# Four sums over head rows, from 128x128 products to 64x64 products in array quarters, in the delta rule of a decoder

## The chip, the core and the metric

The kernel is one launch on one core of a Trainium2 chip: a whole decoder forward pass in f32. The metric is the device time of the launch in microseconds, the median of the runs. The core has TensorE (PE; its weight loads are listed as PEld), VectorE (DVE), ScalarE (ACT), GpSimd (POOL) and SyncE (SP), each with its own instruction stream; they meet in semaphores. TensorE works at 1.2 or 2.4 GHz, and the profile gives the granted share of the higher one.

## What is computed

The pass has several layers. The change is in one of them, a gated delta rule over 64 sequences (B) of 64 positions (T), 8 heads (H) of 64 channels (dk). Cut to what matters:

```python
q = q / (norm(q, axis=-1) + 1e-06)          # per head, over 64 channels
k = k / (norm(k, axis=-1) + 1e-06)
def step(s, qt, kt, vt, at, bt):            # once per position
    spike = ...                             # 0 or 1 per channel
    alpha = sigmoid(at + asp * spike)
    beta = sigmoid(bt[..., None] + sum(spike * bsp, -1, keepdims=True))
    s = s * alpha[..., None]
    pred = einsum('bhk,bhkv->bhv', kt, s)
    s = s + (beta * kt)[..., None] * (vt - pred)[:, :, None, :]
    return s, einsum('bhk,bhkv->bhv', qt, s)
y = y * rsqrt(mean(y * y, axis=-1, keepdims=True) + 1e-6) * head_norm_w
```

The four sums in question run over the 64 channels of a head: the squares of the keys (length of k), the squares of the queries (length of q), the products of key and query at one position (the diagonal of the score matrix), and the squares of the output (the head norm).

## The kernel before, in words

Function delta_rule works in 32 tiles of 128 tokens (two sequences). Channels lie on partitions: two heads share the 128 partitions, so four pairs of heads (DP = 4) and two sequences give HB = 8 blocks of 64 columns, 512 columns in all. The recurrence is solved by levels: for each of six levels of doubling block size TensorE forms triangular parts and inverts them (G and its transpose GT), as 64x64 products that each use one quarter of the 128x128 array. `stay` issues a product for the upper and one for the lower half of the partitions whose output stays on the same half; `cross` issues two whose output lands on the other half. All four quarters are busy where a `cross` alternates with a `stay`. HALVES are the two halves of 64 partitions.

The order is written by hand. Each engine runs front(0), then 32 halves: half(w_, x, y) finishes tile w_ (outputs, head norm, projection), works on the levels of tile x, and starts tile y. A step on TensorE opens with waits on semaphores and issues all its products; they execute in program order. In half the steps of TensorE are z_and_level(0), project_gates, read_v, g_and_gt(0), beta_sums, project_kq, z_and_level(1), corrected, g_and_gt(1), count, project_kq, z_and_level(2), solve, g_and_gt(2), outputs, norms, z_and_level(3), values, head_norm, g_and_gt(3), level_zero, diagonal, z_and_level(4), project_out, g_and_gt(4).

What the change touches, by lines of the profile:
- norms (L1863 to 1866): four products with the squares of the keys as weights and 32 columns of head_sum (a 128x128 matrix of ones inside each head), then the 512-column sum of the queries' squares with head_sum as weights.
- diagonal (L1883): a 512-column sum of the pairs key x query. head_norm (L1976): the same with ysq, the squared output plus q_eps, and head_mean = head_sum/64.
- ScalarE: square (L2070) squares keys and queries in one instruction; log_norms, exp_norms make the lengths; log_queries (L2090) and query_eps (L2095, L2099) make q_eps; log_y and inverse_y (L2123, L2128) the head norm's factor; keep_z(l) (L2105) copies a product of each level.
- VectorE: strengths (L2318 to 2333) turns lengths and e_beta into the strength of each key and crosses lengths and strengths to the other half; normalise_y (L2427).
- GpSimd: scale(l) (L2194), pair (L2211) for the pairs, floor_y (L2217), begin_g (L2224), begin_gt (L2234).

## Time and profile before

| what | value |
|---|---|
| runs | 2264.51, 2269.36, 2286.98 us; median 2269.36 |
| the profiled execution | 2269.79 us, its span 2268.0 us |
| mean granted clock | 0.954 |
| PE busy | 2008.5 us (89%) |
| DVE, ACT, POOL busy | 1494.7, 1108.4, 683.0 us |
| instructions in the span | 93291 |

The span is what lies between the core's first and last instruction. Busy time of an engine is the union of its instructions; for TensorE matmuls are pipelined and their ends modelled, so a busy TensorE need not be at its peak. Starts are reliable. An idle time is given with what ended it; "issue" means that the engine waited for nothing else that the profile shows. Packets of the queue q8 carry TensorE's instructions or those of the other engines from memory, not data. The delta rule takes the stretch from about 1005 to 1895 us.

### The profile page before, as it was taken

The page shows a single profiled execution, that of the slowest core. Times are in us where ns is not written, and L with a number is a line of the kernel's source. Part 1 is how long each engine was busy: PE and PEld are TensorE (multiplying, and loading weights), DVE is VectorE, ACT ScalarE, POOL GpSimd, SP SyncE. Part 2 cuts the span into 40 slices and gives each one's busy share as a digit, 9 for nine tenths or more (in the row PEclk, how much of TensorE's full clock was granted, in tenths as well). Part 3 has the DMA queues.
Part 4 walks back from the last instruction along what each step waited for, and adds up shares of the span by engine and source line. Part 5 has one row for each costly group of instructions (what it writes and reads, how often), then busy time and mean ns, then how long its engine had stood idle before and what let it go on. Part 6 is the DMA issues. An engine that isn't in the chain of part 4 may idle for free. (4 is left out here: it accounts for less than half of the span.)

```text
span 2268.0 us, 93291 instructions
## 1 busy us (share of the span) xinstructions
PE 2008.5 (89%) x41611; PEld 1429.6 (63%) x41611; DVE 1494.7 (66%) x3186; ACT 1108.4 (49%) x1913; POOL 683.0 (30%) x731
## 2 busy tenths in 40 slices
PE   4999997799877697979999999999999997988997
PEld 2666665555535584237888888788888873456446
DVE  7999984466567735777777777777777774354114
ACT  1334445466576665664455444554444543244324
POOL 5766661122132101213333333333333332001000
PEclk8999999899989999989999999999999998996999
DMA  3000000000000001000000000000000001002001
GB/s 95 3 3 3 3 3 2 6 0 0 1 3 12 0 2 32 0 1 4 4 5 4 4 4 4 5 4 4 4 4 4 4 5 52 0 1 75 1 0 38
DMA packets 34551, 22.78 MB, mean 10 GB/s; under 512 B 14857, under 2 KB 30161, under 8 KB 34194
## 3 DMA queue, kind: packets, MB, share of 16 engines
q1 hardware_dynamic: 34194, 17.38, 2.9%
q8 instruction: 303, 4.96, 0.9%
q14 instruction: 54, 0.44, 0.1%
HBM read 15.27 MB, written 2.10 MB: 8 GB/s over the span
## 5 line engine op out<-in xcount | busy, mean ns | idle before, releaser
L1798 PEld LDWEIGHTS psum<-dr_kq,dr_kSq 64*64 64x64 f32 x6144 | 198.4, 135 | 65.5 <-issue 55.3
L1798 PE MATMUL psum<-dr_kq,dr_kSq 64*64 64x64 f32 x6144 | 224.7, 222 | 7.6 <-POOL dr_G L2224 2.5
L2105 ACT ACTIVATE dr_Y<-psum 128x256 f32<-128x256 f32 x160 | 62.9, 393 | 313.7 <-PE psum L1804 312.7
L1798 PE MATMUL psum<-dr_GT,dr_Y 64*64 64x32 f32 x5120 | 186.8, 221 | 7.1 <-issue 6.5
L1804 PE MATMUL psum<-dr_G,dr_CT 64*64 64x32 f32 x5120 | 185.9, 222 | 1.5 <-issue 1.4
L1798 PEld LDWEIGHTS psum<-dr_GT,dr_Y 64*64 64x64 f32 x5120 | 165.9, 135 | 14.2 <-issue 9.7
L1804 PEld LDWEIGHTS psum<-dr_G,dr_CT 64*64 64x64 f32 x5120 | 166.7, 135 | 2.6 <-issue 2.5
L2194 POOL TENSOR_TENSOR dr_kSq<-dr_kSq,dr_decay 128x256 f32<-128x256 f32 x128 | 99.1, 775 | 210.5 <-PE psum L1798 207.5
L1804 PE MATMUL psum<-dr_Y,dr_GT 64*64 64x32 f32 x4096 | 147.0, 219 | 13.1 <-issue 11.3
L1804 PEld LDWEIGHTS psum<-dr_Y,dr_GT 64*64 64x64 f32 x4096 | 134.7, 135 | 37.4 <-issue 34.4
L2395 DVE COPY_PREDICATED dr_PT<-dr_level_masks,psum 128x256 f32<-128x256 uint32 x192 | 102.5, 534 | 84.2 <-PE psum L1798 81.2
L2385 DVE TENSOR_TENSOR dr_CT<-psum,dr_minus_masks 128x256 f32<-128x256 f32 x192 | 78.4, 422 | 82.6 <-PE psum L1798 82.6
L2370 DVE TENSOR_TENSOR dr_kq<-dr_kq,dr_decay 128x512 f32<-128x512 f32 x128 | 114.1, 892 | 0.1
L547 ACT ACTIVATE attn_probsT<-psum 128x1024 f32<-128x1024 f32 x32 | 32.8, 1024 | 160.6 <-PE psum L379 160.6
L517 POOL TENSOR_TENSOR attn_probs<-attn_exp,attn_row_inv 128x1024 f32<-128x1024 f32 x32 | 61.0, 1905 | 110.7 <-DVE attn_row_inv L481 110.7
L510 POOL TENSOR_TENSOR attn_q<-attn_by_cos,attn_by_sin 128x512 f32<-128x512 f32 x64 | 80.2, 1274 | 12.6 <-DVE attn_by_sin L450 12.1
L2217 POOL TENSOR_TENSOR dr_ysq<-dr_ysq,dr_q_eps 128x512 f32<-128x512 f32 x32 | 40.5, 1266 | 136.1 <-ACT dr_ysq L2118 136.1
L510 POOL TENSOR_TENSOR attn_k<-attn_by_cos,attn_by_sin 128x512 f32<-128x512 f32 x64 | 80.0, 1273 | 1.6 <-DVE attn_by_sin L450 1.2
L3004 DVE COPY topk_outs<-psum 128x512 f32<-128x512 f32 x16 | 11.0, 690 | 99.9 <-PE psum L2894 99.9
L2413 DVE TENSOR_TENSOR dr_GT<-dr_GT,psum 128x256 f32<-128x256 f32 x160 | 66.3, 414 | 15.7 <-PE psum L1798 15.7
L2202 POOL TENSOR_TENSOR dr_push<-dr_spikes_t,dr_alpha_spike 128x512 f32<-128x512 bf16 x32 | 37.9, 1184 | 118.1 <-ACT dr_spikes_t L2053 118.1
L399 PE MATMUL psum<-attn_heads,attn_woT 128*128 128x128 f32 x512 | 64.9, 281 | 6.9 <-ACT attn_heads L556 6.9
(389 smaller groups left out, 5523.4 us busy)
## 6 DMA issues: line engine op xcount, KB each, us to landing
topk_w<-in_L_ffn_w_dram SPq DMA_DIRECT2D x16, 256.0 KB, 5.3
attn_w_x_rows<-in_x_dram SPq DMA_DIRECT2D x4, 512.0 KB, 5.4
out_dram<-store_rows SPq DMA_DIRECT2D x4, 512.0 KB, 3.6
dout_w<-in_L_attn_Wff_dram SPq DMA_DIRECT2D x3, 256.0 KB, 2.9
attn_w_rows<-in_L_attn_Wq_dram SPq DMA_DIRECT2D x1, 256.0 KB, 5.4
attn_w_rows<-in_L_attn_Wk_dram SPq DMA_DIRECT2D x1, 256.0 KB, 4.8
attn_w_rows<-in_L_attn_Wv_dram SPq DMA_DIRECT2D x1, 256.0 KB, 4.2
attn_w_rows<-in_L_attn_Wo_dram SPq DMA_DIRECT2D x1, 256.0 KB, 3.6
```

The lines of the kernel that those rows point to most:

```text
L399: last = nc.tensor.matmul(Y_BANK, w.o[:, hp, :], heads[:, :, hp, :], start=(hp == 0), stop=(hp == HP - 1))
L510: pool.tensor_tensor(qk[kind][g][:, hg, c, :], by_cos[kind][c][:, :], by_sin[kind][1 - c][:, :], ALU.add if c else ALU.subtract).then_inc( ...
L517: pool.tensor_tensor(probs[:, :, :].rearrange("p n (b t) -> p b n t", b=2), expd[:, :, :, :].rearrange("p (b e) g t -> p b (e g) t", b=2), ...
L1798: last = nc.tensor.matmul(out(r), lhsT(r), rhs(r), start=True, stop=True)
L1804: last = nc.tensor.matmul(out(HALVES[1 - j]), lhsT(r), rhs(r), start=True, stop=True)
L2105: act.activation(half_of(Y[l], l, 0), ZG[:, ZS].rearrange("p (m l) -> p m l", l=1 << l), ACT.Copy).then_inc(z_kept[l], 1)
L2194: pool.tensor_tensor(ks, ks, total.unsqueeze(2).to_broadcast([P, HB * (LR >> l), 1 << l]), ALU.mult).then_inc(kS_scaled[l], 1)
L2217: pool.tensor_tensor(ysq[:, :], ysq[:, :], q_eps[par(w_)][:, :], ALU.add).then_inc(floored, 1)
L2370: dve.tensor_tensor(right, right, pair[:, :, 0].unsqueeze(1).unsqueeze(3).to_broadcast([P, 2, HB * (LR >> l), L]), ALU.mult).then_inc(scal ...
L2385: dve.tensor_tensor(right4(CT[l], l), out[:, 0, :, :, :], minus.to_broadcast(shape), ALU.mult).then_inc(ct_kept[l], 1)
L2395: dve.copy_predicated(right4(PT[u], l), mask.bitcast(U32).to_broadcast(shape), out[:, 1, :, :, :]).then_inc(pt_kept[l], 1)
L2413: dve.tensor_tensor(right, right, GTB[:, ZS].rearrange("p (m l) -> p m l", l=1 << l), ALU.add).then_inc(gt_kept[l], 1)
```

## The change

The four sums become 64x64 products. norms and diagonal become one step, norms_and_diagonal: for each pair of heads a staying product of 128 columns for the pairs and, beside it, crossing products with four columns for the keys' lengths. head_norm becomes head_norms: for each pair of heads a crossing product of 128 columns for the squares of the queries (of tile y) and a staying one for ysq (of tile w_). The squares of the queries are written to the other half by two instructions of their own, square_queries, so that crossing brings them back. beta_sums crosses too, and the bias is loaded crossed, so that lengths and strengths are made on the crossed half at once; only the strengths are copied back. On ScalarE the logarithm of the queries moves behind exp_norms, query_eps behind inverse_y. On GpSimd pair moves ahead of scale(3). The diagonal's bank is F2 now, level zero's F1.

```diff
         def beta_sums(y):
...
-                for j, r in enumerate(HALVES):
-                    nc.tensor.matmul(SUMS.rearrange("p (n b) c -> p b n c", b=2)[r, b, :, 0], h_t[:, b * T:(b + 1) * T],
+                for j in range(2):
+                    nc.tensor.matmul(SUMS.rearrange("p (n b) c -> p b n c", b=2)[HALVES[1 - j], b, :, 0], h_t[:, b * T:(b + 1) * T],
...
-        def norms(w_, y):
+        def norms_and_diagonal(w_, y):
...
             pe.wait_ge(sq_ready, upto(y))
-            for hp in range(DP):
-                last = nc.tensor.matmul(N2[:, hp, :], sq[:, 0, hp * TT:(hp + 1) * TT],
-                                        w.head_sum[:, DK - NC // 2:DK + NC // 2], start=True, stop=True)
-            last.then_inc(n2_ready, 1)
-            nc.tensor.matmul(F1[:, :], w.head_sum[:, :], sq[:, 1, :], start=True, stop=True).then_inc(q2_ready, 1)
+            pe.wait_ge(paired, upto(y))
+            for c in range(DP):
+                at = slice(c * TT, (c + 1) * TT)
+                last_d = stay(lambda r: F2[r, at], lambda r: w.head_sum[r, r], lambda r: pairs[r, at])
+                for n in (2 * c, 2 * c + 1):
+                    last_n = cross(lambda r: N2[r, n, :], lambda r: sq[r, 0, wide(n)],
+                                   lambda r: w.head_sum[r, r.start:r.start + NC])
+            last_n.then_inc(n2_ready, 1)
+            last_d.then_inc(diag_ready, 1)
...
-        def diagonal(y):
-
-            pe.wait_ge(paired, upto(y))
-            pe.wait_ge(logq_ready, upto(y))
-            nc.tensor.matmul(F1[:, :], w.head_sum[:, :], pairs[:, :], start=True, stop=True).then_inc(diag_ready, 1)
...
-        def head_norm(w_, y):
-
-            u = par(w_)
+        def head_norms(w_, y):
+
             if y is not None:
                 pe.wait_ge(logn_ready, upto(y))
-            pe.wait_ge(floored, upto(w_))
-            nc.tensor.matmul(E0[:, :], w.head_mean[:, :], ysq[:, :], start=True, stop=True).then_inc(yms_ready, 1)
+                pe.wait_ge(q_squared, upto(y))
+            if w_ is not None:
+                pe.wait_ge(floored, upto(w_))
+            for c in range(DP):
+                at = slice(c * TT, (c + 1) * TT)
+                if y is not None:
+                    last_q = cross(lambda r: F1[r, at], lambda r: w.head_sum[r, r], lambda r: sq[r, 1, at])
+                if w_ is not None:
+                    last_m = stay(lambda r: E0[r, at], lambda r: w.head_mean[r, r], lambda r: ysq[r, at])
...
-            act.activation(sq[:, :, :], kSq[par(y)][:, :, :], ACT.Square).then_inc(sq_ready, 1)
+            act.activation(sq[:, 0, :], kSq[par(y)][:, 0, :], ACT.Square).then_inc(sq_ready, 1)
+
+        def square_queries(y):
+
+            for j, r in enumerate(HALVES):
+                last = act.activation(sq[HALVES[1 - j], 1, :], kSq[par(y)][r, 1, :], ACT.Square)
+            last.then_inc(q_squared, 1)
...
-            by_pair = length[:, :].rearrange("p (n b) -> p n b", b=2)
-            for j, r in enumerate(HALVES):
-                for b in range(2):
-                    last = dve.tensor_scalar(by_pair[r, :, b], norm[HALVES[b], :, j], 1e-6, None, ALU.add)
-            last.then_inc(length_ready, 1)
+            dve.tensor_scalar(length[:, :], norm[:, :], 1e-6, None, ALU.add).then_inc(length_ready, 1)
...
-                dve.tensor_copy(crossed[HALVES[1 - j], 0, :], length[r, :])
-                last = dve.tensor_copy(crossed[HALVES[1 - j], 1, :], strength[r, :])
+                last = dve.tensor_copy(crossed[HALVES[1 - j], :], strength[r, :])
```

On TensorE, in a half of before, these rows (line, operation, output and operands, columns, repeats) stand between the end of outputs and the second step behind; runs of the same two rows are left out:

```order
L1863 MATMUL psum<-dr_head_sum,dr_sq 128x32 x4
L1866 MATMUL psum<-dr_sq,dr_head_sum 128x512
L1798 MATMUL psum<-dr_kq,dr_kSq 64x2x32 x2
...
L1874 MATMUL psum<-dr_wv,dr_h 64x256 x4
L1804 MATMUL psum<-dr_Y,dr_GT 64x32 x2
...
L1798 MATMUL psum<-dr_kq,dr_kSq 64x2x32 x16
L1883 MATMUL psum<-dr_pairs,dr_head_sum 128x512
L1798 MATMUL psum<-dr_kq,dr_kSq 64x2x32 x2
```

This is the first half, which finishes no tile and so has no head norm. The same place of the changed kernel, where L1798 is `stay` and L1804 `cross`:

```order
L1798 MATMUL psum<-dr_pairs,dr_head_sum 64x128 x2
L1804 MATMUL psum<-dr_head_sum,dr_sq 64x4 x4
L1798 MATMUL psum<-dr_pairs,dr_head_sum 64x128 x2
L1804 MATMUL psum<-dr_head_sum,dr_sq 64x4 x4
...
L1798 MATMUL psum<-dr_kq,dr_kSq 64x2x32 x2
...
L1878 MATMUL psum<-dr_wv,dr_h 64x256 x4
L1804 MATMUL psum<-dr_sq,dr_head_sum 64x128 x8
L1804 MATMUL psum<-dr_Y,dr_GT 64x32 x2
```

The pairs' sum has moved ahead, beside the keys', and the queries' sum behind values; the rows for one sum are now two to eight products where there was one.

On ScalarE, half of before, from the copy of kSq on:

```order
L2065 ACTIVATE dr_kSq<-psum 128x1024
L2105 ACTIVATE dr_Y<-psum 128x64x4
L2114 ACTIVATE dr_U<-psum 128x512
L2070 ACTIVATE dr_sq<-dr_kSq 128x1024
L2118 ACTIVATE dr_ysq<-psum 128x512
L2080 ACTIVATE dr_log_n<-psum,dr_floor 128x8
L2090 ACTIVATE dr_log_q<-psum,dr_floor 128x512
L2075 ACTIVATE dr_e_beta<-dr_gate_in 128x8
L2105 ACTIVATE dr_Y<-psum 128x32x8
L2086 ACTIVATE dr_norm<-dr_log_n 128x8
L2095 ACTIVATE dr_log_q<-dr_log_q 128x512
L2099 ACTIVATE dr_q_eps<-dr_log_q,dr_q_floor 128x512
```

And of the changed kernel, from the squares of the keys on:

```order
L2078 ACTIVATE dr_sq<-dr_kSq 128x512
L2131 ACTIVATE dr_ysq<-psum 128x512
L2083 ACTIVATE dr_sq<-dr_kSq 64x512 x2
L2094 ACTIVATE dr_log_n<-psum,dr_floor 128x8
L2089 ACTIVATE dr_e_beta<-dr_gate_in 128x8
L2118 ACTIVATE dr_Y<-psum 128x32x8
L2099 ACTIVATE dr_norm<-dr_log_n 128x8
L2103 ACTIVATE dr_log_q<-psum,dr_floor 128x512
L2136 ACTIVATE dr_RV<-psum 128x512
L2141 ACTIVATE dr_W<-dr_RV 128x512
L2108 ACTIVATE dr_log_q<-dr_log_q 128x512
L2112 ACTIVATE dr_q_eps<-dr_log_q,dr_q_floor 128x512
```

The queries' logarithm stands behind keep_z(3) now (dr_Y 128x32x8), and the head norm's two (dr_RV, dr_W) ahead of the rest of the queries' part.

## Rows read from the trace of the kernel before

**Rows 1.** The page: busy time, share of the span and instructions of each engine.
```profile
PE 2008.5 (89%) x41611; PEld 1429.6 (63%) x41611; DVE 1494.7 (66%) x3186; ACT 1108.4 (49%) x1913; POOL 683.0 (30%) x731
```

**Rows 2.** The pairs' sum, L1883: duration min/median/max in ns, first and last start.
```profile
L1883 PEld LDWEIGHTS psum<-dr_pairs,dr_head_sum x64: 186/188/189, 1015.0 to 1853.5; 128*128 128x128 f32 x64
```

**Rows 3.** The delta rule's window: us; busy (x) of PE, PEld, DVE, ACT, POOL; clock.
```profile
1015.00:1853.50 838.50, 800.83 (x26143) 677.39 (x26141) 630.35 (x1666) 414.56 (x677) 309.79 (x310) 0.99 0.02 4
```

**Rows 4.** Who waited, TensorE's weight loads, 1050 to 1850 us: total, times, longest.
```profile
PEld psum L1798 <- issue: 65.0, 86, 1.5
PEld psum L1804 <- issue: 40.5, 58, 1.6
```

**Rows 5.** Timeline of weight loads: start, us, what [idle before it].
```profile
1504.09 0.14 PEld L1798 LDWEIGHTS psum<-dr_kq,dr_kSq 64*64 64x64 f32 x2 [0.76 <-issue]
...
1516.42 0.13 PEld L1804 LDWEIGHTS psum<-dr_Y,dr_GT 64*64 64x64 f32 x1 [0.42 <-issue]
...
1520.92 0.13 PEld L1798 LDWEIGHTS psum<-dr_GT,dr_Y 64*64 64x64 f32 x1 [0.80 <-issue]
```

**Rows 6.** The instruction queue, 1100 to 1800 us: packets, MB, share.
```profile
q8 instruction: 174, 2.85, 1.7%
```

**Rows 7.** DMA in 40 slices of 0.4 us from 1510, 1482 and 1375 us.
```profile
GB/s 41 0 0 0 0 0 0 0 0 0 41 0 0 0 0 0 0 0 0 0 41 0 0 0 0 0 0 0 0 0 41 0 0 0 0 0 0 0 0 41
...
GB/s 0 0 0 41 0 0 0 0 0 0 0 0 41 0 0 0 0 0 0 0 0 41 0 0 0 0 0 0 0 0 0 41 0 0 0 0 0 0 0 0
...
GB/s 0 0 0 0 0 0 41 0 0 0 0 0 0 0 0 41 0 0 0 0 0 0 0 0 41 0 0 0 0 0 0 0 0 0 0 41 0 0 0 0
```

**Rows 8.** Timeline of TensorE's products, 1495.9 to 1504.1 us: start, us, what.
```profile
1495.89 1.08 PE L1863 MATMUL psum<-dr_head_sum,dr_sq 128*128 128x32 f32 x8
...
1497.86 0.27 PE L1798 MATMUL psum<-dr_kq,dr_kSq 64*64 64x64 f32 x2
...
1498.79 0.23 PE L1798 MATMUL psum<-dr_kq,dr_kSq 64*64 64x64 f32 x2
1498.94 1.08 PE L1874 MATMUL psum<-dr_wv,dr_h 128*64 128x256 f32 x8
1499.95 1.13 PE L1976 MATMUL psum<-dr_ysq,dr_head_mean 128*128 128x512 f32 x2
1501.01 0.25 PE L1804 MATMUL psum<-dr_Y,dr_GT 64*64 64x32 f32 x2
...
1503.04 1.13 PE L1883 MATMUL psum<-dr_pairs,dr_head_sum 128*128 128x512 f32 x2
1504.09 0.27 PE L1798 MATMUL psum<-dr_kq,dr_kSq 64*64 64x64 f32 x2
```

**Rows 9.** The same, 1512.6 to 1512.8 us: 128x128 weights, 128 columns.
```profile
1512.57 0.39 PE L1844 MATMUL psum<-dr_h,dr_wk 128*128 128x128 f32 x2
1512.79 0.39 PE L1845 MATMUL psum<-dr_h,dr_wq 128*128 128x128 f32 x2
```

**Rows 10.** Timelines of ScalarE, then VectorE: start, us, what [idle before it].
```profile
1518.04 1.02 ACT L2065 ACTIVATE dr_kSq<-psum 128x1024 f32<-128x1024 f32 x1
...
1522.92 0.60 ACT L2118 ACTIVATE dr_ysq<-psum 128x512 f32<-128x512 f32 x1 [1.30 <-PE psum L1798]
...
1524.87 0.69 ACT L2090 ACTIVATE dr_log_q<-psum,dr_floor 128x512 f32<-128x512 f32 x1 [0.67 <-PE psum L1866]
...
1528.02 0.60 ACT L2123 ACTIVATE dr_RV<-psum 128x512 f32<-128x512 f32 x1 [0.25 <-PE psum L1976]
1528.65 0.63 ACT L2128 ACTIVATE dr_W<-dr_RV 128x512 f32<-128x512 f32 x1
...
1500.64 0.69 DVE L2318 TENSOR_SCALAR dr_length<-dr_norm 64x4 f32<-64x4 f32 x4
...
1502.20 0.17 DVE L2332 COPY dr_crossed<-dr_length 64x8 f32<-64x8 f32 x1
...
1503.39 0.68 DVE L2427 TENSOR_TENSOR dr_yn<-dr_W,psum 128x512 f32<-128x512 f32 x1
```

More of the change, by code:

```diff
@@ L1715, in delta_rule @@
     logit, gate_in = s.sb("logit", [P, HB]), s.sb("gate_in", [P, HB])
-    e_beta, log_n, norm = s.sb("e_beta", [P, HB]), s.sb("log_n", [P, DP, 2]), s.sb("norm", [P, DP, 2])
+    e_beta, log_n, norm = s.sb("e_beta", [P, HB]), s.sb("log_n", [P, HB]), s.sb("norm", [P, HB])
     length, square_n, denominator = s.sb("length", [P, HB]), s.sb("square_n", [P, HB]), s.sb("denom", [P, HB])
     inverse, strength, active = (s.sb(n, [P, HB]) for n in ("inverse", "strength", "active"))
-    crossed = s.sb("crossed", [P, 2, HB])
+    crossed = s.sb("crossed", [P, HB])
     log_q, q_eps = s.sb("log_q", [P, HB * T]), two("q_eps", [P, HB * T])
@@ L1990, in front @@
             count(y)
-            norms(None, y)
+            norms_and_diagonal(None, y)
             values(y)
-            diagonal(y)
+            head_norms(None, y)
             level_zero(y)
@@ L2000, in end @@
             outputs(w_)
-            head_norm(w_, None)
+            head_norms(w_, None)
             project_out(w_)
@@ L2027, in half @@
             if y is not None:
-                norms(w_, y)
+                norms_and_diagonal(w_, y)
             z_and_level(w_, x, 3)
@@ L2031, in half @@
                 values(y)
-            if w_ is not None:
-                head_norm(w_, y)
+            if w_ is not None or y is not None:
+                head_norms(w_, y)
             g_and_gt(w_, x, 3)
@@ L2079, in log_norms @@
             act.wait_ge(n2_ready, upto(y))
-            act.activation(log_n[:, :, :], N2[:, :, NC // 2 - 1:NC // 2 + 1], ACT.Ln, bias=floor[:, :]
-                           ).then_inc(logn_ready, 1)
+            act.activation(log_n[:, :], N2[:, :, 0], ACT.Ln, bias=floor[:, :]).then_inc(logn_ready, 1)
         def exp_norms(y):
             act.wait_ge(logn_ready, upto(y))
-            act.activation(norm[:, :, :], log_n[:, :, :], ACT.Exp, scale=0.5).then_inc(norm_ready, 1)
+            act.activation(norm[:, :], log_n[:, :], ACT.Exp, scale=0.5).then_inc(norm_ready, 1)
         def log_queries(y):
@@ L2134, in front @@
             square(y)
+            square_queries(y)
             exp_beta(y)
@@ L2171, in half @@
                 exp_norms(y)
-                query_eps(w_, y)
+                log_queries(y)
             if w_ is not None:
@@ L2175, in half @@
                 inverse_y(w_)
+            if y is not None:
+                query_eps(w_, y)
             keep_z(x, 4)
@@ L2222, in begin_g @@
             eye = w.eye2[:, :].unsqueeze(1).to_broadcast([P, HB, T])
-            pool.wait_ge(strong, upto(y))
-            pool.tensor_tensor(G[u][:, :, :], eye, strength[:, :].unsqueeze(2).to_broadcast([P, HB, T]), ALU.mult
+            pool.wait_ge(turned, upto(y))
+            pool.tensor_tensor(G[u][:, :, :], eye, crossed[:, :].unsqueeze(2).to_broadcast([P, HB, T]), ALU.mult
                                ).then_inc(g0_made, 1)
@@ L2251, in half @@
             scale(x, 2)
+            if y is not None:
+                pair(y)
             scale(x, 3)
@@ L2254, in half @@
                 floor_y(w_)
-            if y is not None:
-                pair(y)
             scale(x, 4)
@@ L2338, in keep_v @@
             dve.wait_ge(v_ready, upto(y))
-            dve.wait_ge(turned, upto(y))
+            dve.wait_ge(length_ready, upto(y))
             dve.tensor_tensor(v[par(y)][:, :, :, :], F0[:, :].rearrange("p (b n v) -> p b n v", b=2, v=DK),
-                              crossed[:, 0, :].rearrange("p (n b) -> p b n", b=2).unsqueeze(3).to_broadcast([P, 2, DP, DK]),
+                              length[:, :].rearrange("p (n b) -> p b n", b=2).unsqueeze(3).to_broadcast([P, 2, DP, DK]),
                               ALU.mult).then_inc(v_kept, 1)
@@ L2374, in parts @@
             u, L = par(x), 1 << l
-            out = (F2 if l == 0 else LV)[:, :].rearrange("p (w n c l) -> p w n c l", w=2, n=HB, l=L)
+            out = (F1 if l == 0 else LV)[:, :].rearrange("p (w n c l) -> p w n c l", w=2, n=HB, l=L)
             masks = [m[:, l:l + 1, :].rearrange("p o (c l) -> p o c l", l=L) for m in (w.levels, w.minus_levels)]
```

30 lines of the change are left out of this document (17 added, 13 removed).

## The prediction

> **What bounds the kernel now.** I read in this order: the page for the shares of the engines; one window over the whole delta rule; the timeline of TensorE over one half; its weight loads with what ended their idle time; last the packets of the instruction queue in short windows.
>
> The page has TensorE busy for 89% of the span, ahead of VectorE with 66% [rows 1]. The sum of pairs comes once for each of 32 tiles, first at 1015.0, last at 1853.5 us [rows 2]; between them lie 31 halves, so one half takes 838.5/31 = 27.05 us. In it TensorE is busy 96%, VectorE 75%, ScalarE 49%, GpSimd 37%, with a granted clock of 0.99, the 2.4 GHz level [rows 3]. So it looks as if TensorE's array were the bound, and whatever shortens its work were worth 31 times its price. The weight loads say something else. Between 1050 and 1850 us, 29.6 halves, those of the 64x64 products stand idle for 65.0 + 40.5 = 105 us by "issue" [rows 4]. Idle time behind the long sums is normal: 0.76 us after each 512-column sum that 64x64 products follow [rows 5], and there are three a half, 3 x 29.6 x 0.76 = 67 us. Some 38 us are left, 1.3 us a half, and they lie in the middle of a step: at 1516.42 and 1520.92 us TensorE had stood still 0.42 and 0.80 us beyond the load before, inside a row of 64x64 products that, by the code, share one wait at their head [rows 5].
>
> What is late there is the program. In 700 us the queue that carries nothing but instructions, q8, moved 174 packets [rows 6]. That is 4.02 us for each, and over 700/27.05 = 25.9 halves 6.72 packets a half. A half has (26143 + 26141)/31 = 1687 recorded products and loads [rows 3], so a packet brings 251 of them; with waits and the few that records miss, I count 256 (2.85 MB in 174 packets is 16.4 KB, 64 bytes for each of 256). In the window from 1510 us a slice is 0.4 us long, and packets start in slices 0, 10, 20, 30 and 39 [rows 7]. The one of 1514.0 to 1514.4 comes 2.0 to 2.4 us before the stall ends at 1516.42, that of 1518.0 to 1518.4 some 2.5 to 2.9 us before 1520.92. So a packet can be used about 2.5 us after its start, and the next starts only 1.4 us later although TensorE starves: one is fetched at a time. Three dense stretches have 39, 28 and 29 slices for 4, 3 and 3 intervals [rows 7]: 96 x 0.4 / 10 = 3.84 us a packet. A half needs 6.72 of them, 25.8 us out of 27.05, and the array's own work is 27.05 - 1.3 = 25.8 us too. The kernel sits where two bounds cross, and the long sums, which use the array for a microsecond on four instructions, are the places where the fetch catches up.
>
> **The change part by part.**
> 1. Removed from TensorE, per half: the four key-length products and the queries' sum, 1495.89 to 1497.86; the heads' mean, 1499.95 to 1501.01; the pairs' sum, 1503.04 to 1504.09 [rows 8]: 1.97 + 1.06 + 1.05 = 4.08 us. Eight heads of a 64x64 step take 0.93 us from first to last row, 0.06 for each pass, but from the last such row to a product of another shape it is 0.15 (1498.79 to 1498.94) [rows 8]; two such changes of shape go, some 0.2 us. Together 4.3 us, for 7 products. Each f32 product is two loads and two matmuls (L1883: x64 loads for 32 tiles [rows 2], its matmuls x2 [rows 8]): 28 instructions.
> 2. Added: 8 + 16 products in norms_and_diagonal, 8 + 8 in head_norms, 40 in all, 160 instructions. No row shows a 64x64 product of 128 columns. Bounds: in 64x64 steps a pass of all four quarters takes 0.058 us (16 passes between 1497.86 and 1498.79 [rows 8]); 128 columns on the full array take 0.11 a pass (1512.57 to 1512.79 for two [rows 9]). Keys' side: 8 heads x 2 x 0.058 = 0.93 us, beside it pairs 4 x 2 x 0.11 = 0.88. head_norms: 4 x 2 x 0.11 = 0.88. Together 1.8 us if quarters overlap as they do in the present steps, 1.4 if 128 columns cost what 64 do, 3.6 if the two kinds go one after the other. I take 1.8, because the four quarters overlap in every 64x64 step now. On the array that is 4.3 - 1.8 = 2.5 us less a half.
> 3. Instructions: +160 - 28 = +132 a half, 132/256 = 0.52 packets. 6.72 + 0.52 = 7.24.
> 4. beta_sums crosses instead of staying: same products, nothing.
> 5. ScalarE: one square of 1024 columns (1.0 us, as L2065) becomes one of 512 (0.60, as L2118) and two on 64 rows [rows 10]. No row has those two; they lie between 0.2 (the small ones on VectorE take 0.17) and 0.6 each. I take 0.6, since what shrinks is the rows, not the columns: +0.8 us on an engine at 49%. Queued behind them are the logarithm of the lengths, e_beta and keep_z(3), none over 0.6. So keep_z(3) ends at most 0.6 + 1.2 + 3 x 0.6 = 3.6 us after y_ready; TensorE asks for it after norms_and_diagonal, z(3), values and head_norms, 0.93 + 1.08 + 1.01 + 0.88 = 3.9 us.
> 6. VectorE: four TENSOR_SCALARs (0.69 us) become one (0.17), four copies become two (0.17 each) [rows 10]: some -0.7 us. It is hidden behind TensorE, and VectorE has 27.05 - 20.3 us to spare, so I count nothing; were VectorE on the path, it would be 0.7 x 31 = 22 us gained. G now waits for the crossed strengths, two copies behind those that GT waits for; it is made after GT anyway.
> 7. GpSimd: pair moves ahead of scale(3). It waits for kSq, ready at 1518.04 + 1.02 = 1519.06 [rows 10]; with no instruction on GpSimd there over 1.5 us, pair and scale(3) are done by 1522.1. z(3) asks for that at 1524.9 (27.05 after 1497.86), some 1 us earlier now: hidden. The sum of pairs leaves its place after level_zero.
>
> The sum: the array's own work falls from 25.8 to 23.3 us a half; the program needs 7.24 packets. At 3.85 us (the 3.84 of the three stretches, rounded up because the one with the long stalls has 3.9) that is 27.9 us, so the fetch sets the pace: +0.82 a half, +25 us in 31 halves. Ahead of the first half and after the last TensorE waits for others and has slack for fetching; there the shorter sums give back what I put at 3 us, a little more than the 2.5 of one half. 2269.8 + 22 = 2292 us. The profiled execution took 2269.8 (its span 2268.0), the median 2269.4, so the two need no correction.
> Bounds of the packet: 3.73 us (28 slices for 3) gives 27.0 a half, -1.5 in 31, with the ends -4; single intervals of 9 slices, 3.6 us, give 26.1 and -33; the mean over all, slow stretches included, 4.02, gives 29.1 and +63.
>
> The Trainium skill (Runtime: Kernel Launch, Instruction fetch mechanics) says that the next block of 256 instructions is fetched while the present one runs and that this stays hidden, since instructions are dispatched more slowly than blocks arrive. By that rule the time would be rival B's. The trace agrees on the block (16.4 KB a packet) and not on the hiding: 1.3 us a half are lost in mid-step.
>
> **The rivals.** (A) The fetch sets the pace: 2292, between 2266 and 2325 (3.73 to 4.0 us a packet). For it: stalls where no semaphore is waited for, each ending about 2.5 us after a packet. Against: the interval is known only to 3%.
> (B) Fetching keeps up. Either packets come faster when they are always asked for, or the stalls were something else. It decides from 27.05/7.24 = 3.74 us a packet downwards. At 3.5 us a half is 25.3: 2269.8 - 54 = 2216. With the stalls as they are (1.3) it is 24.6: 2194; with none 23.3: 2154, and VectorE's 20.3 us a half [rows 3] would not yet stop it. For it: single intervals of 3.6 us. Against: none of the three stretches averages under 3.73.
> (C) A new wait on top of A. The queries' logarithm now stands ahead of the head norm's two on ScalarE and waits for the same step of TensorE, so that project_out waits for 0.69 + 0.60 + 0.63 us of ScalarE and 0.68 of VectorE after head_norms [rows 10]: 2.6 us. TensorE comes to project_out after g(3), level_zero and z(4), 2.0 (1501.01 to 1503.04) + 1.1 (as z(3), 1497.86 to 1498.94) = 3.1 us [rows 8]. It decides once that margin of 0.5 us is used up, as it would be if VectorE took one more instruction ahead of normalise_y. Price 0.5 us a half where TensorE does not starve at that place already: 2292 + 16 = 2308. For it: the margin was larger before, since the queries' part ran earlier. Against: TensorE comes later when it starves.
> (D) The quarters don't overlap at 128 columns: 3.6 us instead of 1.8. Array 23.3 + 1.8 = 25.1 a half, still under the fetch's 27.9: it changes A's time little, up to 2300.
>
> **How the numbers follow.** A 0.70, B 0.14, C 0.11, D 0.05. The likeliest is A, 2292; A alone spans 2266 to 2325. The range 2262 to 2325 reaches a little below A for packets a shade under 3.73 us, and leaves out B and packets beyond 4.0. Within 1% of 2269.4 is 2246.7 to 2292.0, about what a measurement of this kernel can tell from no change; A's middle sits on its edge. Faster 0.13 (B); slower half of A and nearly all of C and D, 0.48; same 0.39.
>
> **What would show it.** Right: some 7.2 packets of q8 a half, evenly 3.8 to 3.9 us apart, and more issue stalls in mid-step (27.9 - 23.3 = 4.6 us a half), while norms_and_diagonal and head_norms take 0.9 to 1.0 us each. Wrong: packets closer than 3.7 us (B); VectorE's normalise_y ending idle time of TensorE at project_out (C); the two steps at 1.7 us and more (D).

## The result, and the profile after

The changed kernel takes 2284.67 us (median of 20 runs, 2269.37 to 2297.89) against 2269.33 us (20 runs, 2255.38 to 2291.43) for the kernel before: a ratio of 1.0071, 95% interval 1.0049 to 1.0093. It is 0.7% slower, 15 to 17 us. The profiled execution took 2286.32 us, the one before 2269.79.

The page of the changed kernel, its line of busy engines and that of the instruction queue, answering [rows 1]:

```profile
PE 1973.4 (86%) x43723; PEld 1455.5 (64%) x43723; DVE 1502.1 (66%) x3026; ACT 1131.3 (50%) x1977; POOL 708.6 (31%) x731
...
q8 instruction: 319, 5.23, 0.9%
```

TensorE is busy 35 us less than before, and the kernel is 16 us longer. Nothing else became busy enough to be the bound.

The pairs' sum, by which the half was measured in [rows 2], no longer exists as one product. The product of values by L1878 (L1874 before) recurs once for each tile in both kernels. Its weight loads, duration min/median/max in ns, first and last start, before:

```profile
L1874 PEld LDWEIGHTS psum<-dr_wv,dr_h x256: 132/137/232, 1013.2 to 1849.8; 128*64 128x64 f32 x128
```

and after:

```profile
L1878 PEld LDWEIGHTS psum<-dr_wv,dr_h x256: 132/136/230, 1012.5 to 1859.9; 128*64 128x64 f32 x128
```

The last of the 8 loads of a tile starts about 0.5 us behind the first, so a half takes (836.6 - 0.5)/31 = 26.97 us before and (847.4 - 0.5)/31 = 27.32 us after. That is +0.35 us, +11 us in 31 halves. The other 6 us lie ahead of the first half and behind the last (2268.0 - 836.6 = 1431.4 before, 2284.6 - 847.4 = 1437.2 after).

The delta rule's window after, columns as in [rows 3]:

```profile
1015.00:1853.50 838.50, 750.51 (x27815) 687.57 (x27813) 629.73 (x1492) 431.37 (x727) 330.05 (x305) 0.99 0.02 5
```

Who waited, TensorE's weight loads from 1050 to 1850 us, after, answering [rows 4] (total us, times, longest):

```profile
PEld psum L1798 <- issue: 51.2, 73, 1.6
PEld psum L1804 <- issue: 51.0, 87, 1.4
PEld psum L1878 <- issue: 2.5, 2, 1.3
PEld psum L1844 <- issue: 2.1, 3, 1.2
```

The granted clock is the same 0.99, the 2.4 GHz level. TensorE is busy 50 us less in the same window; its clock is not the reason. The waits by "issue" look about as large as before (105 us then), but then 67 us of them stood behind the three long sums of each half, which are gone. With the smaller lines they are 107 us now. Some 11 us of them (29 times 0.39) stand behind values. So they did before, in a line of its own (L1976, 11.2 us) that the 105 us leave out. The other 96 us lie nearly all in mid-step: over 800/27.32 = 29.3 halves that is 3.3 us a half, where it was 1.3.

The instruction queue from 1100 to 1800 us after, for [rows 6]:

```profile
q8 instruction: 186, 3.05, 1.8%
```

and DMA in 40 slices of 0.4 us from 1490 us, after (the 20 is another queue's):

```profile
GB/s 0 0 0 41 0 0 0 0 0 0 0 0 0 41 0 0 0 0 0 0 0 0 41 0 0 0 0 0 0 0 20 41 0 0 0 0 0 0 0 0
```

One packet comes every 700/186 = 3.76 us (4.02 before), 27.32/3.76 = 7.26 of them a half. Those of this stretch start in slices 3, 13, 22 and 31, at 1491.2, 1495.2, 1498.8 and 1502.4 us. The weight loads after, timeline, with the idle time ahead of each:

```profile
1501.26 1.01 PEld L1804 LDWEIGHTS psum<-dr_W,dr_GT 64*64 64x64 f32 x32 [0.31 <-issue]
...
1504.96 0.13 PEld L1798 LDWEIGHTS psum<-dr_PT,dr_U 64*64 64x64 f32 x1 [0.86 <-issue]
...
1508.84 0.13 PEld L1798 LDWEIGHTS psum<-dr_ysq,dr_head_mean 64*64 64x64 f32 x1 [0.54 <-issue]
```

In the trace the last packets ahead of these stalls start at 1498.85, 1502.41 and 1506.24 us, so the stalls end 2.4 to 2.6 us after a packet's start, as before. The third falls inside head_norms, one of the new steps. This is the rule and not three chosen cases: of the stalls between two loads of the same tiles from 1050 to 1850 us (40 before, 81 after; idle for more than 0.15 us) eight in ten end 2.27 to 2.83 us after a packet's start before and 2.27 to 2.77 after, although packets are 3.8 us and more apart. Of the 212 packets of that time, 132 have a stall that ends 2.15 to 2.95 us after their start.

The new steps in the timeline of TensorE's products after:

```profile
1505.09 0.33 PE L1798 MATMUL psum<-dr_pairs,dr_head_sum 64*64 64x128 f32 x2
...
1505.99 0.22 PE L1798 MATMUL psum<-dr_kq,dr_kSq 64*64 64x64 f32 x1
...
1507.09 1.08 PE L1878 MATMUL psum<-dr_wv,dr_h 128*64 128x256 f32 x8
1508.11 0.33 PE L1804 MATMUL psum<-dr_sq,dr_head_sum 64*64 64x128 f32 x2
...
1508.84 0.32 PE L1798 MATMUL psum<-dr_ysq,dr_head_mean 64*64 64x128 f32 x2 [0.30 <-issue]
...
1509.56 0.25 PE L1804 MATMUL psum<-dr_Y,dr_GT 64*64 64x32 f32 x4
```

norms_and_diagonal takes 0.90 us (1505.09 to 1505.99). head_norms takes 1.45 us to g(3), of which 0.54 is the stall: 0.9 us of work. The array did get its time back, and has nothing to do in it.

### The profile page after: what moved, and what is told of

Read it like the earlier page. It is cut to its first block and busy times, and to the rows that moved or that the text cites. A ratio compares the mean times of both kernels' runs of the same rounds, so it can differ in the third digit from the quotient of the medians.

```text
span 2284.6 us, 97423 instructions
## 1 busy us (share of the span) xinstructions
PE 1973.4 (86%) x43723; PEld 1455.5 (64%) x43723; DVE 1502.1 (66%) x3026; ACT 1131.3 (50%) x1977; POOL 708.6 (31%) x731
## 5 line engine op out<-in xcount | busy, mean ns | idle before, releaser
L1798 PE MATMUL psum<-dr_kq,dr_kSq 64*64 64x64 f32 x6144 | 234.0, 222 | 27.6 <-issue 17.9
L1798 PEld LDWEIGHTS psum<-dr_kq,dr_kSq 64*64 64x64 f32 x6144 | 206.2, 135 | 44.5 <-issue 32.2
L1804 PE MATMUL psum<-dr_G,dr_CT 64*64 64x32 f32 x5120 | 196.1, 223 | 15.9 <-issue 15.8
L1798 PE MATMUL psum<-dr_GT,dr_Y 64*64 64x32 f32 x5120 | 191.6, 221 | 13.5 <-issue 12.4
L1798 PEld LDWEIGHTS psum<-dr_GT,dr_Y 64*64 64x64 f32 x5120 | 171.5, 135 | 20.3 <-issue 15.5
L1804 PEld LDWEIGHTS psum<-dr_G,dr_CT 64*64 64x64 f32 x5120 | 172.6, 136 | 18.0 <-issue 17.2
L1804 PE MATMUL psum<-dr_Y,dr_GT 64*64 64x32 f32 x4096 | 150.7, 219 | 11.4 <-issue 9.8
L2210 POOL TENSOR_TENSOR dr_kSq<-dr_kSq,dr_decay 128x256 f32<-128x256 f32 x128 | 123.2, 963 | 119.4 <-PE psum L1798 115.6
L1804 PEld LDWEIGHTS psum<-dr_Y,dr_GT 64*64 64x64 f32 x4096 | 140.3, 136 | 14.2 <-issue 12.0
L2227 POOL TENSOR_TENSOR dr_pairs<-dr_kSq 128x512 f32<-128x512 f32 x32 | 40.7, 1272 | 143.1 <-ACT dr_kSq L2073 143.1
```

What stands on the lines that cost most here:

```text
L1798: last = nc.tensor.matmul(out(r), lhsT(r), rhs(r), start=True, stop=True)
L1804: last = nc.tensor.matmul(out(HALVES[1 - j]), lhsT(r), rhs(r), start=True, stop=True)
L2210: pool.tensor_tensor(ks, ks, total.unsqueeze(2).to_broadcast([P, HB * (LR >> l), 1 << l]), ALU.mult).then_inc(kS_scaled[l], 1)
L2227: pool.tensor_tensor(pairs[:, :], kSq[u][:, 0, :], kSq[u][:, 1, :], ALU.mult).then_inc(paired, 1)
```

## The experiments

Each was run beside the kernel before. "Half" is worked out as above from the first and last load of values; "packets" are those of q8 from 1100 to 1800 us. The difference in instructions to the kernel before comes from the recorded weight loads (PEld) of the page: (n - 41611) x 2 / 32 for a tile. Some runs lack a few matmul records, so the loads are the better count.

| kernel | instructions a tile | ratio to before (95%) | half, us | packets | us for one |
|---|---|---|---|---|---|
| before | 0 | 1 | 26.97 | 174 | 4.02 |
| e5_fewest | +6 | 0.9967 (0.9937 to 0.9997) | 26.43 | 180 | 3.89 |
| e4_before_split | +36 | 1.0034 (1.0004 to 1.0064) | 27.13 | 176 | 3.98 |
| e1_wide | +60 | 0.9981 (0.9939 to 1.0022) | 26.70 | 182 | 3.85 |
| e2_wide_heads | +84 | 1.0016 (0.9980 to 1.0053) | 27.16 | 183 | 3.83 |
| after | +132 | 1.0071 (1.0049 to 1.0093) | 27.32 | 186 | 3.76 |
| e3_narrow | +228 | 1.0279 (1.0225 to 1.0333) | 28.97 | 185 | 3.78 |

The whole time and the halves do not always say the same, and most of the difference goes with the granted clock of the whole run. Of the kernel before beside e9_heads_first, runs at 0.943 took 2290.8 and 2291.0 us, runs at 0.958 took 2258.9 to 2262.9. This lies outside the delta rule, where every run's profile has a clock of 0.98 to 1.00 from 1015 to 1830 us: from 2000 to 2150 us the profile of e10_fewest_heads has 0.75 where the one of the kernel before has 0.85.

What is left at an equal clock can be estimated by a straight line of time over clock through the runs of each kernel, read at 0.953, less that of the kernel before beside it. Beside it stands 31 times the change of the half:

| us against the kernel before | at an equal clock | 31 halves |
|---|---|---|
| e5_fewest | -16 | -17 |
| e10_fewest_heads | -14 | -15 |
| e11_wide_heads_first | -12 | -12 |
| e1_wide | -11 | -8 |
| e2_wide_heads | 0 | +6 |
| e4_before_split | +3 | +5 |
| e9_heads_first | +13 | +11 |
| e7_extra_sum | +20 | +20 |
| e8_before_extra | +28 | +19 |
| e3_narrow | +59 | +62 |

Ten of the twelve kernels that differ from the one before had a slightly lower median clock (0.9465 to 0.9515 against 0.953); whether they cause it or met it by chance is not shown, so the ratios stand as they are.

**First set: the same sums in more or fewer instructions.** e1_wide keeps the change and its quarters, but takes 512 columns in each product.

```diff
+            last_d = stay(lambda r: F2[r, :], lambda r: w.head_sum[r, r], lambda r: pairs[r, :])
             for c in range(DP):
-                at = slice(c * TT, (c + 1) * TT)
-                last_d = stay(lambda r: F2[r, at], lambda r: w.head_sum[r, r], lambda r: pairs[r, at])
...
-            for c in range(DP):
-                at = slice(c * TT, (c + 1) * TT)
+            for at in (slice(0, HB * T),):
```

> The changed kernel with the same columns in fewer instructions: the pairs' sum and the two sums of head_norms are two products of 512 columns for each direction and not eight of 128. That takes 6 + 12 = 18 products, 72 instructions, out of a half; TensorE's columns, the waits and all other engines stay. Theory F (the fetch of TensorE's instructions sets the pace, one packet of 256 instructions each 3.8 us): 72/256 x 3.8 = 1.07 us less a half, 33 us in 31 halves, 2252 us where the changed kernel has 2285. Rival R (the array's own time and the waits for other engines set it): same columns, same waits, 2285, or some us more if the long products of two quarters no longer overlap.

Measured: 2271.19 us against 2275.81 (0.9981). Against the changed kernel that is 0.9981/1.0071 = 0.991, or 20 us less, for 72 instructions fewer a tile and the same columns. The direction is that of the fetch, the size 20 of the 33 us expected. The pace fits that: a packet every 3.85 us instead of 3.76, so the queue is no longer asked without a pause. The other theory, that only columns and waits count, had no change at all here.

e2_wide_heads does this for head_norms alone (48 instructions fewer), by the second piece of the diff above.

> As the run before but only head_norms is made of 512-column products: 12 products, 48 instructions a half less. F: 0.71 us a half, 22 us, 2263 us. R: 2285.

Measured: 2282.04 us, 1.0016; against the changed kernel some 12 us less. Again the direction, and about half of the size.

e3_narrow goes the other way: 64 columns for each product where the changed kernel has 128.

```diff
-            for c in range(DP):
-                at = slice(c * TT, (c + 1) * TT)
+            for c in range(2 * DP):
+                at = slice(c * T, (c + 1) * T)
```

> The other way: the same sums in products of 64 columns, 8 more for the pairs and 16 more for head_norms, 96 instructions a half more; the columns are the same, and a pass of 64 columns takes 0.058 us against 0.11 for 128, so the array's time is the same. F: 96/256 x 3.8 = 1.43 us a half, 44 us, 2329 us. R: 2285 to 2290.

Measured: 2344.17 us, 1.0279; 47 us above the changed kernel, for 96 instructions more. Its page:

```profile
PE 1991.0 (85%) x45259; PEld 1472.4 (63%) x45259; DVE 1503.2 (64%) x3026; ACT 1132.6 (48%) x1977; POOL 707.7 (30%) x731
```

its instruction queue from 1100 to 1800 us:

```profile
q8 instruction: 185, 3.03, 1.9%
```

and the window of the same 700 us, columns as in [rows 3]:

```profile
1100.00:1800.00 700.00, 599.06 (x23422) 549.69 (x23413) 505.25 (x1191) 345.42 (x584) 262.01 (x244) 0.99 0.02 5
```

The changed kernel has, in the same 700 us:

```profile
1100.00:1800.00 700.00, 630.58 (x23516) 578.46 (x23510) 532.24 (x1259) 363.90 (x614) 278.31 (x257) 1.00 0.02 5
```

Both issue 23,400 to 23,500 products, brought by 185 and 186 packets, while the array is busy 32 us less in e3_narrow. That is what a fixed rate of instructions looks like: more of them in a half do not make more of them in a microsecond. In these two kernels, and in e9_heads_first below (186 packets), a packet takes 3.76 to 3.78 us.

e4_before_split starts from the kernel before and cuts its three sums of 512 columns into four products of 128 each. The array has the same columns, TensorE 36 instructions more.

```diff
-            nc.tensor.matmul(F1[:, :], w.head_sum[:, :], pairs[:, :], start=True, stop=True).then_inc(diag_ready, 1)
+            for hp in range(DP):
+                at = slice(hp * TT, (hp + 1) * TT)
+                last = nc.tensor.matmul(F1[:, at], w.head_sum[:, :], pairs[:, at], start=True, stop=True)
+            last.then_inc(diag_ready, 1)
```

> The kernel before with its three 512-column sums each in four products of 128 columns: 9 products, 36 instructions a half more, no columns more. F: at most 0.53 us a half, 17 us; less, since the kernel before has stretches where the fetch is ahead, and these instructions lie in them: some 8 us, 2277 against 2269. R: 2269, or a few us less since the weight load of the long sum is hidden better.

Measured: 2283.61 us against 2275.81, 1.0034 (1.0004 to 1.0064): 8 us more, the 8 us expected. But this run does not show a price of instructions. The halves give +5 us and the runs at an equal clock +3. The same sum in four products is also a little longer on the array: from the head mean to g(3) and from the pairs' sum to z(4) it is 1.09 us where it was 1.06, for the norms 1.98 where it was 1.95, at the least over 29 halves. That is 0.1 us a half, 3 of the 5 us. The stalls other than those behind the long sums and values are 40 us from 1050 to 1850 us, and 39 in the kernel before. So by the halves the 36 more instructions cost at most some 2 us before the change, which can't be told from nothing.

**Second set: array time against instructions.** e7_extra_sum adds to the changed kernel one product of 512 columns on the full array whose result is overwritten at once: 4 instructions, and some 1.0 us of array. From values to g(3) it adds 1.05 us at the least over 29 halves (2.99 against 1.94).

```diff
+            if w_ is not None:
+                nc.tensor.matmul(E0[:, :], w.head_mean[:, :], ysq[:, :], start=True, stop=True)
```

> The changed kernel with one more product a half: the head mean as a 128x128 product of 512 columns just ahead of head_norms, which overwrites it. 4 instructions and about 1.05 us of the array, with two changes of shape 1.3 us. F: the array has 27.3 - 23.3 = 4 us a half to spare, so 4/256 x 3.8 = 0.06 us a half, 2 us, ratio to before 1.008; it could reach 1.012 where the stretch around it is not short of instructions. R: 1.05 to 1.3 us a half, 33 to 40 us, ratio 1.022 to 1.025.

e8_before_extra puts the same product into the kernel before, ahead of its own mean over heads. There it adds 0.85 us (1.91 from the first mean to g(3), where it was 1.06).

```diff
+            nc.tensor.matmul(E0[:, :], w.head_mean[:, :], ysq[:, :], start=True, stop=True)
```

> The kernel before with the same extra product (the head mean made twice): 4 instructions, 1.05 us of the array a half. F: before, the array's own work (25.8) and the fetch (25.8) are equal, so between 0.5 and 1.05 us a half, 15 to 33 us, ratio 1.007 to 1.014, clearly more than in e7_extra_sum. R: 33 us, ratio 1.014, and the same as there.

Measured: e7_extra_sum 2291.06 us against 2270.04, 1.0095 (1.0061 to 1.0129), so 0.0024 above the changed kernel, some 5 us. That is near the 1.008 of the fetch and far from the 1.022 to 1.025 of the array. e8_before_extra 2304.35, 1.0162 (1.0125 to 1.0199), 37 us above the kernel before. That is above both ranges expected for it, and more than 31 x 0.85 = 26 us of added array work can explain; at an equal clock it is 28 us. The profiled halves say the same less steeply: 27.60 us against 27.32 in the one, (1870.2 - 1014.4 - 0.5)/31 = 27.59 against 26.97 in the other, so 9 and 19 us in 31 halves. Of 1.05 us of added array work 0.28 reached the half in the changed kernel, of 0.85 us 0.62 in the kernel before. The same work costs less than half as much where the fetch sets the pace. The kernel before reacts to columns, though not in full. The weight loads of e7_extra_sum from 1050 to 1850 us, who waited:

```profile
PEld psum L1804 <- issue: 60.4, 82, 1.6
PEld psum L1798 <- issue: 38.5, 52, 1.5
PEld psum L1977 <- issue: 12.7, 30, 1.5
```

With the smaller lines these are 115 us. 0.76 us of each half stands behind the added product, as behind every long sum [rows 5], 22 us in 29 halves, and 11 us behind values; 82 us are left in mid-step, 2.8 us a half where it was 3.3. So about half of the added microsecond went into time in which TensorE would have starved, and the packets went from 186 to 184. The half comes from 1009.8 and 1866.0 us, first and last load of values. The size is known only to some 5 us.

**Third set: a wait that the prediction had not seen.** In the changed kernel level_zero writes the bank from which ScalarE reads the sum of the queries' squares, and so it waits for the logarithm of them (dr_log_q). Before, it did not. By their first weight loads, level_zero starts 1.28 us after g(3) in the mean of 28 halves, where it was 0.94. In the halves in which no stall falls between them it is 1.12, so the wait itself is 0.18 us (0.08 by the first products, 1.05 where it was 0.97); the rest is starving. In e6_head_first ScalarE makes the head norm's logarithm and exponential before the queries' logarithm.

```diff
-                log_queries(y)
...
+                log_queries(y)
```

> The changed kernel with the head norm's logarithm and exponential ahead of the queries' logarithm on ScalarE, so that project_out is asked for 0.69 us sooner. F: no change, ratio to before 1.007 (1.003 to 1.011). Rival C (project_out waits for this row): up to 0.5 us a half less, 15 us, ratio 1.000.

Measured: 2298.01 us against 2270.04, 1.0137 (1.0100 to 1.0173). Neither expectation held: it is slower than the changed kernel by 0.0066, 15 us. The tile dr_log_q in e6_head_first, who waited for it (us, times):

```profile
who waited for it (us, times):
  PE psum L1798: 28.0, 31
```

and the timelines of ScalarE and TensorE around it in one half:

```profile
1515.07 0.60 ACT L2136 ACTIVATE dr_RV<-psum 128x512 f32<-128x512 f32 x1 [2.05 <-PE psum L1798]
1515.69 0.63 ACT L2141 ACTIVATE dr_W<-dr_RV 128x512 f32<-128x512 f32 x1
1516.23 0.67 ACT L2103 ACTIVATE dr_log_q<-psum,dr_floor 128x512 f32<-128x512 f32 x1
...
1517.05 1.09 PE L1798 MATMUL psum<-dr_kq,dr_kSq 64*64 64x64 f32 x30 [1.11 <-ACT dr_log_q L2103]
```

TensorE stands 1.11 us ahead of level_zero until the logarithm is done, in 31 halves, 28 us in all. In the changed kernel's timelines:

```profile
1509.78 0.69 ACT L2103 ACTIVATE dr_log_q<-psum,dr_floor 128x512 f32<-128x512 f32 x1 [1.86 <-PE psum L1804]
...
1510.61 0.24 PE L1798 MATMUL psum<-dr_kq,dr_kSq 64*64 64x64 f32 x1
```

it ends at 1510.47 and level_zero starts at 1510.61, 1.05 us after g(3), where it was 0.97 before: a wait of a tenth here. So e6 tested another thing than it was made for. The output's chain (rival C) gained 0.69 us on ScalarE and nothing came of it; what stood close to the path was level_zero's new wait. Of its further 1.06 us a half, (1870.9 - 1013.4 - 0.5)/31 = 27.65 less 27.32 = 0.33 reached the half. The rest fell into time in which TensorE would have starved.

Is this wait a part of the slowdown, then? e9_heads_first puts head_norms ahead of values, so that the logarithm is asked for a microsecond earlier and is done when TensorE comes to level_zero.

```diff
-            if y is not None:
-                values(y)
...
+            if y is not None:
+                values(y)
```

> The changed kernel with head_norms ahead of values, so that the queries' logarithm, for which level_zero waits (1.28 us from g_and_gt(3) to level_zero where it could be 0.94), is out some 1 us earlier. No instruction more or less. F: TensorE is short of instructions, so a wait of 0.34 us is time in which they arrive anyway: nothing gained, ratio to before 1.007 (1.003 to 1.010), the packets still 3.8 us apart. Rival W (the new wait at level_zero is what made the change slower): 0.34 us a half less, 10 us, ratio 1.002.

Measured: 2292.36 us against 2269.38, 1.0075 (1.0043 to 1.0107), the ratio of the changed kernel. The first load of a tile's values now comes after head_norms, the half is (1860.8 - 1013.3 - 0.5)/31 = 27.32 us as well, with 186 packets. In its timelines, ScalarE's and TensorE's,

```profile
1504.44 0.69 ACT L2103 ACTIVATE dr_log_q<-psum,dr_floor 128x512 f32<-128x512 f32 x1 [1.48 <-PE psum L1804]
...
1505.54 0.25 PE L1804 MATMUL psum<-dr_Y,dr_GT 64*64 64x32 f32 x2
...
1506.50 1.13 PE L1798 MATMUL psum<-dr_kq,dr_kSq 64*64 64x64 f32 x32
```

the logarithm ends at 1505.13, before g(3) has begun, and level_zero follows g(3) by 0.96 us. By the loads it is 0.94 in the halves without a stall, so the wait is gone, but the mean of 28 halves is still 1.18: what is left is a wait for instructions. Taking it away gains nothing as long as fetching sets the pace.

**Fourth set: keeping what is good.** e5_fewest has the wide products of e1_wide, keeps the keys' lengths and the strengths as in the kernel before, and counts spikes in one product of 512 columns instead of four of 128. The core of its diff against the changed kernel:

```diff
+            last_d = stay(lambda r: F2[r, :], lambda r: w.head_sum[r, r], lambda r: pairs[r, :])
-                for n in (2 * c, 2 * c + 1):
-                    last_n = cross(lambda r: N2[r, n, :], lambda r: sq[r, 0, wide(n)],
-                                   lambda r: w.head_sum[r, r.start:r.start + NC])
+            for hp in range(DP):
+                last_n = nc.tensor.matmul(N2[:, hp, :], sq[:, 0, hp * TT:(hp + 1) * TT],
+                                          w.head_sum[:, DK - NC // 2:DK + NC // 2], start=True, stop=True)
```

> A version with the array's gain and without the instructions: head_norms and the pairs' sum as 512-column products in quarters (as in e1_wide), the keys' lengths as the four 128x128 products of the kernel before with its strengths, and count as one product of 512 columns. 126 instructions a half fewer than the changed kernel, 6 more than before; the array's own work about 24.4 us a half against 25.8 before and 23.3 changed. F: the fetch needs 6.74 packets, 25.6 us at 3.8; where some stretches are slow for other reasons some 26.2 us, so 0.8 us a half under the kernel before and 1.1 under the changed one: ratio to before 0.989, about 2245 us. R (array and waits): between the two in array time and with the older waits, ratio between 1.00 and 1.007.

Measured: 2258.31 us against 2270.04, 0.9967 (0.9937 to 0.9997), a third of the gain expected. A half takes 26.43 us where 26.97 was, 0.54 of the 0.8 us expected; at an equal clock the gain is some 16 us. Its page:

```profile
PE 1970.9 (88%) x41615; PEld 1427.6 (63%) x41707; DVE 1508.3 (67%) x3186; ACT 1131.8 (50%) x1977; POOL 700.5 (31%) x731
```

It has 6 instructions a tile more than the kernel before and 38 us less of array work, and of that it gets 7 us by the ratio and 17 by the profiled halves. By the saturated pace its packets, 6.72 + 6/256 = 6.74, would take 25.4 us. It does not reach that: a packet takes 3.89 us.

e10_fewest_heads and e11_wide_heads_first put head_norms ahead of values in e5_fewest and in e1_wide (the latter also with the count in one product); their diffs are those shown.

> e5_fewest with head_norms ahead of values. There the fetch has some slack (packets 3.9 us apart against 3.78 where it is saturated), and level_zero waits 0.5 us. F: now the wait counts, at least in part: 0.2 to 0.5 us a half, 6 to 15 us under e5_fewest, ratio to before 0.990 to 0.995. W: 0.5 us a half, 15 us.

> e1_wide with head_norms ahead of values and count as one product of 512 columns: 6 instructions a half fewer than e1_wide, the keys' lengths still in quarters. F: 6/256 x 3.8 = 0.09 us a half and little of the wait, 3 to 8 us under e1_wide, ratio to before 0.995 to 0.998. W: the wait at level_zero and 15 us, ratio 0.991.

Measured: e10_fewest_heads 2259.06 us against 2269.38, 0.9938 (0.9905 to 0.9972). e11_wide_heads_first 2256.41, 0.9941 (0.9908 to 0.9975), with a half of (1837.3 - 1013.1 - 0.5)/31 = 26.57 us and 183 packets. Both are 0.6% faster than the kernel before and 1.3% faster than the changed one. The second lies a little under the 0.995 to 0.998 that the fetch had for it, and short of the 0.991 of theory W. That the order of the two steps helps in them is not shown: the intervals of e5_fewest and e10_fewest_heads overlap, and their halves are 26.43 and 26.48 us. The wait of 0.5 us that was to be won in e10_fewest_heads is one of weight loads (1.44 us from g(3) to level_zero in e5_fewest, 0.94 in e10_fewest_heads); the products themselves started only 0.08 us earlier (1.05 and 0.97). Against the changed kernel these versions have 126 and 78 instructions fewer a tile. Against the kernel before they have 6 and 54 more, so there it is the array's work that was saved. What keeps e5_fewest and e10_fewest_heads a microsecond a half above 25.4 us stays open. A queue that is ahead by only about one packet would lose in dense stretches of 64x64 products what it can't make up in sparse ones, but no run here took that apart.

## Why the prediction was right, and where its terms were off

It gave 2292 us in a range of 2262 to 2325; the median is 2284.67. Its mechanism, rival A, is what the runs show. Its main term was too large: +25 us for 31 halves, and the halves give +11. That the median stands 15 us up, and so closer to 2292, is in part luck. The runs of the changed kernel had a median granted clock of 0.951, those of the kernel before 0.953 in its later sets. By the changed kernel's line of time over clock that is worth some 3 us, and no term of the sum stood for it.

**The two bounds.** That the kernel before was held by the array in part is borne out by e8_before_extra (columns almost without instructions, +37 us by the ratio, +19 by the halves), and that it starved in part by its stalls of 1.3 us a half. That it would react to instructions alone is not shown: e4_before_split's 5 us are mostly the array's. In the changed kernel both are shown: fewer instructions with the same columns gain 20 us (e1_wide), more cost 47 (e3_narrow), and added array time costs about a quarter of itself by the halves (e7_extra_sum). The rule of the Trainium skill that was weighed there (Runtime: NRT & Kernel Launch, Instruction fetch mechanics), that fetching stays hidden behind the dispatch, does not hold here: 3.3 us of a half are stalls, which end when a packet has come.

**The array's work.** Predicted 0.93 us for norms_and_diagonal and 0.88 for head_norms; measured 0.90 and 0.9 without its stall. Rows of 128 columns follow one another at 0.11 us with quarters overlapping: rival D is out. The mid-step idle time was to be 4.6 us a half and is 3.3. Of the difference 0.58 is the half itself, 27.32 instead of 27.9. The other 0.7 us says that the half without stalls is 24.0 us and not 23.3. The steps in question gave back 2.25 us and not 2.5 (norms_and_diagonal 0.88 us at the least for 1.95 + 1.05, values to g(3) 1.94 for 2.07), and level_zero's new wait took 0.1 to 0.2; the rest stays open.

**Instructions and packets.** +132 a half predicted; the page's 43723 against 41611 gives (2112 x 2)/32 = 132. 7.24 packets predicted; 27.32/3.76 = 7.26 measured.

**The packet: the term that was mis-sized.** The step took 3.85 us, from three dense stretches of the kernel before. A saturated queue delivers in 3.76 (after) and 3.78 (e3_narrow). 7.24 x 3.77 = 27.3 us is the measured half. Why the dense stretches before were slower is not shown; likely they were not saturated throughout, since each contained long sums, during which a packet could wait for room. The text had the bound of 3.73 us for 28 slices and rounded the other way. With 3.77 us the halves give (27.3 - 27.05) x 31 = +8 instead of +25 us; +11 was measured. By the same figure the point from which rival B decides, 3.74 us, was only 0.03 away: B was nearer than its 0.14 said, though it needed packets under about 3.65 us to gain 1%, and no kernel here had a mean under 3.76.

**The ends.** Put at -3 us; the profiled spans give +6 outside the halves. The two profiled executions differ in their granted clock, 0.954 before and 0.949 after, and 0.005 of it goes with some 8 us in the runs of the changed kernel. So the +6 can be the clock's alone, and the -3 is neither confirmed nor refuted.

**ScalarE.** The two squares on 64 rows take 0.63 us each; 0.6 was taken. Timeline of ScalarE after:

```profile
1505.27 0.60 ACT L2131 ACTIVATE dr_ysq<-psum 128x512 f32<-128x512 f32 x1 [1.70 <-PE psum L1798]
1505.89 1.27 ACT L2083 ACTIVATE dr_sq<-dr_kSq 64x512 f32<-64x512 f32 x2
```

**VectorE: a miss that cost nothing.** 0.7 us less a half was predicted; its busy time in the window is 629.73 us, that of [rows 3] 630.35, and the window now holds fewer halves, so it is 20.5 us a half where it was 20.3. The four copies of [rows 10] became two, but one of them is far longer. Groups of VectorE in the delta rule's window (busy us, mean ns), before:

```profile
L2333 DVE COPY dr_crossed<-dr_strength 64x8 f32<-64x8 f32 x62 | 9.9, 160 | 0.0
```

the same group after:

```profile
L2344 DVE COPY dr_crossed<-dr_strength 64x8 f32<-64x8 f32 x60 | 33.0, 550 | 1.4
```

and the timelines of VectorE and GpSimd after, at that place:

```profile
1509.70 1.11 DVE L2344 COPY dr_crossed<-dr_strength 64x8 f32<-64x8 f32 x2
...
1509.75 1.04 POOL L2250 TENSOR_TENSOR dr_GT<-dr_eye,dr_strength 128x512 f32<-128x512 f32 x1 [1.88 <-DVE dr_strength L2341]
```

The 550 ns are a mean of two unlike copies: in the trace the first starts at 1509.70 and takes 0.17 us, the second starts at 1509.88 and takes 0.94. GT now needs the strengths themselves, so GpSimd starts on it at 1509.75, while VectorE makes the crossed copies; before, GT waited for the copies. The second copy and GT end together, at 1510.8. G comes after GT on GpSimd anyway, so nothing waits for them, as item 6 had it.

**GpSimd.** Nothing was to be late, and nothing is: TensorE's list of waits from 1050 to 1850 us has no line for it.

**Rival C.** No wait of project_out for VectorE shows in TensorE's list. But the new wait that C looked for exists at another place: the text followed the logarithm on ScalarE only to the output's chain and not to level_zero, which shares its bank with the queries' sum. It is 0.1 to 0.2 us a half and, by e9_heads_first, free; by e6_head_first, a further microsecond a half at that place costs 10 (halves) to 15 us (ratio).

## What to carry to other kernels

An engine that is 96% busy may still be fed too slowly: look for idle time inside a row of equal instructions behind one wait, and set it against the packets of the instruction queue. Price a change of TensorE's products in both currencies, array time and instructions (here four for each f32 product), and where fetching sets the pace give each small product as many columns as it can take. When a sum moves into another bank or step, list everyone who writes that bank next, not only who reads the result.

## What the runs showed of the hardware that was not expected

- TensorE's instruction queue has a top rate in the mean: one packet of 16.4 KB, by our count 256 instructions, per 3.76 to 3.78 us, in two kernels with 7.26 and 7.66 packets a half (28.97/3.78). Single intervals scatter, from 3.45 to 4.13 us for eight in ten after the change. The mean is 14.7 ns an instruction, while 64x64 f32 products of four quarters, 16 passes in 0.93 us [rows 8], use up four matmuls and four loads in 0.058 us, 7.3 ns each: twice as fast as they can be brought.
- A copy of 64x8 elements on VectorE takes 0.94 us instead of 0.16 when it starts 0.13 us into a 128x512 multiplication on GpSimd, and ends with it, in 31 of 32 tiles. The copy that was under way when the multiplication began took 0.17 us.
- Squaring 512 columns from dr_kSq on ScalarE takes 628 ns on 64 rows (L2083) and 622 ns on 128 (L2078): half of the rows save nothing.
